# The MLP's value half and output one turn later, and one ScalarE copy for the heads' outputs

**Profiler page.** One profiled execution on the slowest core, in us unless ns is written; L12 is line 12 of the kernel. 1 busy time (PEld: TensorE's weight loads), 2 busy tenths in 40 slices (PEclk: granted clock), 3 DMA queues, 4 the chain that ended last, 5 costly groups with the idle time before them and its releaser, 6 DMA issues. The chain is left out here.

```text
span 5249.7 us, 164537 instructions
## 1 busy us (share of the span) xinstructions
PE 4577.8 (87%) x71292; PEld 2647.3 (50%) x71292; DVE 3638.7 (69%) x5228; ACT 3233.7 (62%) x4275; POOL 2203.1 (42%) x1271
## 2 busy tenths in 40 slices
PE   6999999778889889998998599689889888888997
PEld 2433334345555555555555234355555555555554
DVE  4877777267777777777776286477777777777773
ACT  1766656356666676666666156366766666676663
POOL 1111100055555565555654110265555555555551
PEclk6999999799999999999999689799999999999998
DMA  3212110012222222222222220122222222222221
GB/s 76 43 39 41 35 21 3 32 50 60 73 63 70 67 71 62 66 70 61 71 65 54 42 44 2 46 66 71 63 64 67 61 72 65 70 65 69 66 62 33
DMA packets 199210, 291.83 MB, mean 56 GB/s; under 512 B 53252, under 2 KB 75008, under 8 KB 197888
## 3 DMA queue, kind: packets, MB, share of 16 engines
q1 hardware_dynamic: 196744, 277.86, 21.2%
q10 hardware_dynamic: 1728, 3.15, 0.4%
HBM read 65.11 MB, written 13.63 MB: 15 GB/s over the span
## 5 line engine op out<-in xcount | busy, mean ns | idle before, releaser
L1147 PE MATMUL ps<-l_wqk,l_xa 128*128 128x512 f32 x1536 | 813.5, 656 | 83.3 <-DVE l_rs L1565 46.1
L1522 POOL TENSOR_TENSOR l_pn<-l_pe,l_rl 128x1024 f32<-128x1024 f32 x192 | 365.3, 1903 | 912.7 <-DVE l_rl L1603 912.7
L691 DVE TENSOR_REDUCE a_pm<-ps 128x1 f32<-128x512 f32 (+3 forms) x912 | 567.0, 658 | 213.5 <-PE ps L585 210.1
L789 ACT ACTIVATE a_pt<-ps 128x512 f32<-128x512 f32 x864 | 482.5, 600 | 329.2 <-PE ps L591 323.6
L1383 ACT ACTIVATE ps<-l_lmask 128x1024 f32<-128x1024 bf16 x192 | 197.4, 1028 | 544.3 <-DVE l_ot L1612 544.3
L1302 PE MATMUL ps<-l_lnx,l_w 128*128 128x512 f32 (+1 forms) x576 | 338.9, 672 | 219.8 <-ACT l_gl L1470 206.9
L1601 DVE TENSOR_REDUCE l_lsum<-l_pe 128x16 f32<-128x1024 f32 x192 | 234.2, 1220 | 404.9 <-ACT l_pe L1429 404.9
L1147 PEld LDWEIGHTS ps<-l_wqk,l_xa 128*128 128x128 f32 x1536 | 300.4, 207 | 424.5 <-issue 335.5
L1513 POOL TENSOR_TENSOR l_qkn<-l_rc,l_rn 128x1024 f32<-128x1024 f32 x192 | 386.1, 2011 | 279.4 <-DVE l_rn L1583 279.4
L1565 DVE TENSOR_TENSOR l_rs<-ps,l_tab 128x512 f32<-128x512 f32 x768 | 490.9, 681 | 0.0
L1505 POOL TENSOR_TENSOR l_rc<-l_rc,l_rs 128x1024 f32<-128x1024 f32 x192 | 453.9, 2364 | 41.5 <-DVE l_rs L1565 41.5
(11 more groups left out here) (223 smaller groups left out, 9144.7 us busy)
## 6 DMA issues: line engine op xcount, KB each, us to landing
l_vw<-l_vrow SPq DMA_DIRECT2D x1152, 128.0 KB
l_vw<-l_vrow SPq DMA_DIRECT2D x768, 64.0 KB
l_wqk<-in_lWqkv SPq DMA_DIRECT2D x24, 512.0 KB, 4.0
scratch<-a_parts SPq DMA_DIRECT2D x12, 768.0 KB, 4.8
a_qs<-scratch SPq DMA_DIRECT2D x72, 128.0 KB
a_ks<-scratch SPq DMA_DIRECT2D x60, 128.0 KB
l_wv<-in_lWv SPq DMA_DIRECT2D x12, 512.0 KB, 3.3
l_wo<-in_lWo SPq DMA_DIRECT2D x12, 512.0 KB, 4.7
```

Source lines behind the costliest of these rows:

```text
L691: nc.vector.tensor_reduce(to, src, AX.X, ALU.max).then_inc(s1_free, 1)
L789: nc.scalar.activation(pt[:, K % 3, n - GROUPS[k][0], :], ps[:, 3 + N2 % 3, :], ACT.Exp).then_inc(s2_free, 1)
L1147: last = nc.tensor.matmul(ps[:, x, :], xa[:, u, o:o + P], wqk[:, a * INNER + x * CH:a * INNER + (x + 1) * CH], start=True, stop=True)
L1522: nc.gpsimd.tensor_tensor(pn[:, :, :], pe_[:, :, :], rl[:].unsqueeze(2).to_broadcast([P, LH, 2 * WIN]), ALU.mult).then_inc(N["p_done"], 1)
```

**Starting point.**

| | before |
|---|---|
| time, median of 3 runs | 5273.71 us (5245.98 to 5274.47) |
| the profiled execution's own time | 5251.49 us |
| its span in the trace | 5249.7 us |
| TensorE matmul busy | 4577.8 us, 87% |
| VectorE busy | 3638.7 us, 69% |
| ScalarE busy | 3233.7 us, 62% |
| GpSimd busy | 2203.1 us, 42% |
| mean granted TensorE clock | 0.933 |

**Task.**

```python
def attn_layer(x, Wqkv, qs, ksc, Wo):          # 16 heads of 64, windows of 32
    q, k, v = split(x @ Wqkv)
    q = rotate(l2norm(q) * qs); k = rotate(l2norm(k) * ksc)
    return local_attention(q, k, v) @ Wo       # softmax over 64 keys: own window and the one before

def ffn_layer(x, g, bln, W1, b1, W2, b2):      # hidden width 341
    xn = (x - mu) / sqrt(var + 1e-5) * g + bln
    a, gate = split(xn @ W1 + b1)
    return a * gelu(gate) @ W2 + b2

for i in range(6):
    x = attn_layer(shift_tokens(x), ...) + x
    x = ffn_layer(shift_tokens(x), ...) + x
```

**Patch.** On TensorE, the MLP's value half (`other`) and its output (`output`) of turn i - 1 stand behind the next turn's key projection instead of at the end of their own turn; LayerNorm's mean and spread stand behind the key transposes, and the gate half (`gate`) behind the query projection. On ScalarE one instruction copies the heads' outputs of both PSUM banks, where ScalarE and VectorE copied a bank each, and LayerNorm's square stands behind the copy of the values. VectorE's list is rearranged: the query's sum of squares, `product` and `stream` move into the next turn, and the softmax sums stand behind the rotation of the next query. The pipeline has one turn more before the loop. In the lists, cut to what differs:

```diff
@@ -1051,8 +1051,8 @@
         def _(sp):
             pass
 
-    BEFORE = range(-4, 7)
-    TURNS = range(7, 23)
+    BEFORE = range(-4, 8)
+    TURNS = range(8, 24)
 
     def tiles_to(final):
 
@@ -1334,20 +1332,20 @@
 
                 for i in turns:
                     project_qk(i + 3, 1)
-                    ln_mean(i)
-                    ln_spread(i)
+                    other(i - 1)
+                    output(i - 1)
                     transpose_q(i + 2)
                     score(i + 1)
                     transpose_k(i + 2)
+                    ln_mean(i)
+                    ln_spread(i)
                     project_v(i + 2)
-                    gate(i)
                     transpose_p(i)
                     project_qk(i + 4, 0)
+                    gate(i)
                     project(i)
                     ln_variance(i)
                     weigh(i)
-                    other(i)
-                    output(i)
 
             for x in range(2):
                 last = nc.tensor.matmul(ps[:, 4 + x, :], identb[:], lmask[:, 0, :].unsqueeze(1).to_broadcast([P, 8, 2 * WIN]), start=True, stop=True)
@@ -1435,7 +1432,7 @@
                     if t >= 4:
                         act.wait_ge(*done("g_ready", t // 2 - 1))
                     o = t % 2 * P
-                    nc.scalar.activation(ot[:, t // 2 % 2, 0:4, o:o + P], ps[:, 4, :].rearrange("p (g n) -> p g n", n=P), ACT.Copy).then_inc(N["o_read_a"], 1)
+                    nc.scalar.activation(ot[:, t // 2 % 2, :, o:o + P], ps[:, 4:6, :].rearrange("p e (g n) -> p (e g) n", n=P), ACT.Copy).then_inc(N["o_read"], 1)
 
                 def ln_square(i):
                     c = chunk_at(i, 6, final)
@@ -1474,9 +1471,9 @@
                     place_mask(i + 1)
                     square_qk(i + 3, 1)
                     place_q(i + 2)
-                    ln_square(i)
                     place_k(i + 2)
                     place_v(i + 2)
+                    ln_square(i)
                     exponentials(i + 1)
                     place_p(i)
                     square_qk(i + 4, 0)
@@ -1602,15 +1599,6 @@
                     dve.wait_ge(*done("sum_done", t + 1))
                     nc.vector.reciprocal(rl[:], lsum[:]).then_inc(N["rl_done"], 1)
 
-                def take_weighed(t):
-                    if not 0 <= t < tiles:
-                        return
-                    dve.wait_ge(*done("o_ready", t + 1))
-                    if t >= 4:
-                        dve.wait_ge(*done("g_ready", t // 2 - 1))
-                    o = t % 2 * P
-                    nc.vector.tensor_copy(ot[:, t // 2 % 2, 4:8, o:o + P], ps[:, 5, :].rearrange("p (g n) -> p g n", n=P)).then_inc(N["o_read_v"], 1)
-
                 def take_projected(i):
                     n, half = divmod(i - 2, 2)
                     if half == 0 or not 0 <= n < tiles // 2:
@@ -1674,20 +1662,19 @@
                                                    xb[64:P, u, o + 1:o + 1 + CH], ALU.add, ALU.add).then_inc(N["out_done"], 1)
 
                 for i in turns:
-                    take_weighed(i - 1)
+                    sum_qk(i + 3, 0)
+                    rotate_qk(i + 3, 1)
+                    product(i - 1)
+                    stream(i - 1)
+                    subtract_maxima(i + 1)
                     ln_centre(i)
                     ln_scale(i)
-                    rotate_qk(i + 3, 1)
-                    subtract_maxima(i + 1)
                     sum_qk(i + 3, 1)
+                    rotate_qk(i + 4, 0)
                     sums(i + 1)
-                    rotate_qk(i + 4, 0)
                     reciprocal_norms(i + 3)
                     ln_factors(i)
                     take_projected(i)
-                    sum_qk(i + 4, 0)
-                    product(i)
-                    stream(i)
 
             program(0, BEFORE, False)
             with dve.Fori(0, DEPTH - 1) as L:
```

More of the change, by code:

```diff
@@ L954, in layers @@
                     "sd_done", "rmax_done", "rn_done", "mask_placed", "s_ready", "mx_done", "s_read", "exp_done", "sum_done", "rl_done", "p_done", "p_turned", "p_placed",
-                    "v_ready", "v_placed", "o_ready", "o_read_a", "o_read_v", "g_ready", "g_read", "tables_done",
+                    "v_ready", "v_placed", "o_ready", "o_read", "g_ready", "g_read", "tables_done",
                     "mean_ready", "centred", "squared", "var_ready", "dev_done", "rstd_done", "diag_done", "spread_ready", "scaled", "xn_done",
@@ L1094, in next_weights @@
                                     return
-                                if i == 7:
+                                if i == 8:
                                     sp.wait_ge(*done("tables_done", 6))
@@ L1233, in weigh_may_start @@
                                 else:
-                                    pe.wait_ge(*done("o_read_a", t))
-                                    pe.wait_ge(*done("o_read_v", t))
+                                    pe.wait_ge(*done("o_read", t))
                             def weigh(t):
@@ L1261, in project @@
                                         pe.wait_ge(IN["wo_in"], 16 * (L + first + n // 8 + 1))
-                                    pe.wait_ge(*done("o_read_v", 2 * n + 2))
-                                    pe.wait_ge(*done("o_read_a", 2 * n + 2))
+                                    pe.wait_ge(*done("o_read", 2 * n + 2))
                                     pe.wait_ge(*done("g_read", n))
@@ L1376, in place_mask @@
                                 if t >= 2:
-                                    act.wait_ge(*done("o_read_a", t - 1))
-                                    act.wait_ge(*done("o_read_v", t - 1))
+                                    act.wait_ge(*done("o_read", t - 1))
                                 elif t:
```

**After the run.** Change in run time: +5.4%.

| | before | after |
|---|---|---|
| time, median of 4 runs | 5260.99 us (5245.98 to 5274.47) | 5541.26 us (5534.23 to 5557.43) |
| the profiled execution's span | 5249.7 us | 5555.6 us |
| TensorE matmul busy | 4577.8 us, 87% | 4639.6 us, 84% |
| VectorE busy | 3638.7 us, 69% | 3538.3 us, 64% |
| ScalarE busy | 3233.7 us, 62% | 3334.1 us, 60% |

The changed kernel is slower: ratio 1.0538, 95% interval 1.0492 to 1.0583, 280 us. Every engine has a smaller share of the span: most of the added time on TensorE went into waiting.

What follows compares the result with a forecast made beforehand. It took a loop of late sums, normalising, scaling and transposes to set the pace: 18.9 us plus 0.7 for LayerNorm, 19.6 against 18.81 over 192 turns, about 155 us slower; 5,430 us, range 5,280 to 5,540.

Steps and rivals of the forecast that it cites:

- The new loop: Rotation, then VectorE's sums (1.22), GpSimd's normalising (1.90) and scaling (1.90) in series: scaled query 19.45 us after TensorE's transposes.
- LayerNorm in the loop: TensorE's mean and spread move into the loop, about 1.1 us each, squaring 0.6: 2.8 per four turns, 0.7 each.
- The length of a turn: Loop through VectorE, GpSimd and TensorE: 19.6 us against 18.81 before, 0.8 over 192 turns, about 155 us slower.
- the term for a plain turn: The loop without LayerNorm, taken as 18.9 us, because the turn read held a 1.10 us stop in the scores.
- The other side: GpSimd's scaling still precedes TensorE's need, the chain ahead of the rotation contracting; most Gelu wait won, about 5,090 us.

**Why the prediction was right in direction and too small in size.**

**The main cause.** The change puts VectorE's softmax sums behind the rotation of the next query. GpSimd needs the sums for the normalising, which stands in its queue ahead of the scaling of that query, and TensorE needs the scaled query for its next transposes. The transposes wait 385.9 us for it, and with the sums alone moved back the changed kernel took 5154.99 us instead of 5541.26, below the 5263.93 of the kernel before in the same comparison. With the sums alone moved in the kernel before, it took 5554.94, there in part by another path: that order also holds up the heads' outputs and the MLP's last steps on VectorE.

**The new loop: right.** The prediction named this chain, from the rotation through the sums, the normalising and the scaling to the transposes, and said that TensorE's wait for the Gelu would vanish without gain. The Gelu wait fell from 206.9 to 6.3 us, and the time rose by 280 us. With GpSimd's scaling put ahead of the normalising, the changed kernel took 5264.69 us: the place in GpSimd's queue is most of what the late sums cost.

**LayerNorm in the loop: the sum right, its parts in part by luck.** The prediction put 2.8 us per four turns on the mean, the spread and the square that moved into the chain: 1.1, 1.1 and 0.6. In turns at full clock without stops the trace shows 20.15 us with the mean and 19.27 with the spread, against 18.34 for a plain turn, one with neither: 2.74 together. But each matmul adds 0.86 us to TensorE's part of the loop (6.08 against 5.22 from the start of the transposes to the end of the value projection), the square about 0.5, and the rest is mostly a piece that the prediction did not have. In 44 turns with the mean GpSimd's scaling takes about 2.35 us instead of 1.90, while VectorE makes the diagonal of LayerNorm's factors (L1627) beside it:

```profile
1889.71 2.03 DVE L1627 TENSOR_TENSOR l_lns<-ident,l_rdev 128x512 f32<-128x512 f32 x1
...
1891.15 2.35 POOL L1510 TENSOR_TENSOR l_qkn<-l_rc,l_rn 128x1024 f32<-128x1024 f32 x1
```

With both matmuls issued twice the time rose by 107 us: they do lie in the loop.

**The length of a turn: wrong, and with it the time.** The step that failed was the term for a plain turn: the turn read before the change gives a loop of 19.45 us, but it holds a stop of 1.10 us in the scores which most turns lack, so the prediction took 18.9. With LayerNorm that made 19.6, about 155 us in all and 5,430 us; the mean turn measured is 20.22, the kernel lost 280 us and took 5541.26. The loop without stops was not too short (18.34 us where 18.9 was taken). What the sum lacked is TensorE's lower clock behind the new wait: its pieces were read from a turn whose transposes, scores and value projection ran at a granted clock of 1.00, and it had no term for the same work at a lower one. Three stretches of the kernel after, each from the start of a turn's transposes to about the end of its value projection (columns: us; busy and count of TensorE's matmuls, TensorE's weight loads, VectorE, ScalarE and GpSimd; granted TensorE clock, DMA share, GB/s):

```profile
1999.30:2004.60 5.30, 5.27 (x150) 4.03 (x151) 4.46 (x6) 2.12 (x4) 5.30 (x4) 1.00 0.69 184
1670.70:1677.20 6.50, 6.45 (x150) 5.05 (x151) 4.44 (x6) 2.11 (x3) 6.50 (x5) 0.76 0.50 144
1283.40:1292.50 9.10, 7.71 (x150) 5.57 (x151) 5.21 (x6) 2.39 (x4) 6.32 (x3) 0.62 0.22 58
```

The same 150 matmuls take 5.2 us at a granted clock of 1.00 (2.4 GHz), 6.4 at a mean of 0.76 (part of them at 1.2 GHz), and 9.1 at 0.62 with a stop of 1.39 us in the scores. The turns that begin so last 18.34, 19.55 and 22.27 us: what is lost there is not won back, since each following piece waits for the one before it.

Over the 188 turns with a full set of scores, 84 run this stretch at a mean granted clock below 0.95, and are 128.5 us longer for it, beside their stops: 0.68 us a turn. Stops in the stretch, idle time of more than 0.15 us, come to 0.43 a turn. So an estimate from these figures is 18.34 for a plain turn at full clock, 0.69 for LayerNorm, 0.43 for stops and 0.68 for the lower clock: 20.14 us, near the 20.22 measured. The 0.56 us that the prediction's 18.9 had to spare were about what the stops took; the lower clock is what is missing. With the 1.10 left in, the sum would have come to 20.15 us a turn and about 5,530 us, but by luck: one stop would have stood for stops and clock together. In the kernel before, 4 of 188 turns run this stretch below 0.95, with the sums put back 7, with the scaling ahead of the normalising 16: the lower clock came and went with the wait. No run changed the clock alone, so its share of the loss is read from the traces.

**The other side: what it would have been worth.** The prediction gave about 5,090 us for a query that comes in time. With the sums put back the kernel took 5155: the Gelu wait is gone there too (4.7 us), but some of the gain goes into TensorE's wait for the copy of the values, 121.8 us against 22.5 before the change. The gate half, which stood between the value and the query projection, no longer does; that this is the reason is not shown by a run.

**What to carry to other kernels.**

In a pipeline of in-order queues, follow each operation that is moved to its consumers, and from there down the consumer's queue: what stands behind it there is held up too, though it needs nothing of what was moved. An operation that fills a wait of its engine can cost nothing where it stands, and its full length, with all that is queued behind its result, once it is put behind what that engine was waiting for. And when the pieces of a new loop are read from an old turn, ask whether they will run as they did there: here a new wait ahead of TensorE's work was followed, in 84 of 188 turns, by that work at a lower clock.

The Trainium skill's page "Perfetto Trace Analysis", section "Optimization Strategy", says that the same gap repeating on the engine that should be saturated can mean too little room for the next tile. Here a gap of 2.50 us repeated from turn to turn on TensorE, and swapping two lines in VectorE's list, without a change to any tile, took it away (from 385.9 to 8.9 us in all): the order of a queue is another thing to look for.

**What the runs showed of the hardware.**

A wait of about 2.5 us ahead of the transposes was followed by work at full clock in some turns (1.00 from 1999.30) and at a lower mean in others (0.76 from 1670.70), with nearly the same wait ahead of both (2.51 and 2.50 us). So the price of the same short wait differs from turn to turn, here by 1.2 us in the turn (18.34 against 19.55). Of the 86 turns with a wait of 2.4 to 2.6 us, 51 ran the stretch behind it at a mean granted clock below 0.95. What decides between them was not tried.

Some operations of VectorE and GpSimd took longer beside each other. In the changed kernel VectorE's making of the diagonal starts while GpSimd normalises, in 44 turns of 48, and takes 1918 ns on average; with the sums put back, where it does so in one turn of 48, it takes 692. GpSimd's scaling beside the diagonal takes about 2.35 us instead of 1.90 in 44 turns of either kernel. No run set out to test this.
